# One fold of all layers by tensor_reduce, and side work dealt anew over the blocks of a recommendation tower

## The chip, the cores and the metric

The kernel runs on one core of a Trainium2 chip. The metric is the device time of one execution in microseconds. It comes from runs without a profile; beside them there is one profiled execution, whose trace the rows below are read from.

## The reference

For 1024 samples, 32 embedding tables are looked up (16 values each). The rows `e` of shape [1024, 32, 16] go through three layers of a compressed interaction network; each layer's output is summed over its 16 columns, the three sums and 16 dense features go through a small multilayer network.

```python
x0 = xk = e                                   # [1024, 32, 16]
for W in (W0, W1, W2):                        # [32, 32 or 64, 64]
    xk = relu(einsum('bmd,bhd,mhk->bkd', x0, xk, W))
    outs.append(sum(xk, axis=2))              # 64 sums per layer
z = concatenate(outs, axis=1)                 # [1024, 192]
h = relu(concatenate([z, dense_ctx], axis=1) @ W_top1 + b_top1)   # 208 -> 512
h = relu(h @ W_top2 + b_top2)                 # 512 -> 256
y = h @ W_top3                                # 256 -> 1
```

## The kernel before

**Tiles and blocks.** The samples are cut into 8 tiles of 128, and each tile into two blocks of 8 of the 16 columns d (`k` = 0 and 1), so there are 16 blocks. A block's free axis has N = 8 x 128 = 1024 elements, NH = 512 of them in each of two `side`s. All matmuls are float32.

**A block.** A layer is made of outer products on the vector engine (DVE, some on POOL) and matmuls with the weights (PE) that add up in one PSUM bank per layer, `acc[0]` to `acc[2]`. A product covers 128 x 2048 elements (`product`, L525) and is used up by one pair of PE (`pair`, L965), eight matmul instructions. Layer 1 and layer 2 have eight products each; POOL makes two of layer 1 and one of layer 2 (`pool_l1`, `pool_l2`, L62 to L68), DVE the other six and seven. Layer 0 has two products and a small `extra`, and is made one block ahead: each engine runs layer 1 of the block, then layer 0 of the next one, then layer 2. DVE writes products into five slots (`z_dve`), so it can be at most five ahead of PE. In layer 2 the first product of each half (`first_pair_of_x2`, L540) is made in two pieces, so as to start when half of its input is there.

**Between layers.** ScalarE (ACT) turns a finished bank into the next layer's input: `x1_nat` and `x1_swp` (L729, L736) for layer 1, `x2_nat` and `x2_swp` (L748, L764) for layer 2, each four or eight activations of 512 elements into the banks `xq`, and `x1_pool`, `x2_pool` into `xs` for POOL. `rep` (L775) copies the rows for layer 0.

**Side work of a tile.** The sums over d: after block 0, `set_relu` (L784) writes the relu of each layer's bank into `zrelu[l]`. After block 1, `add_relu` (L559; for layer 2 L594, in the next tile) adds the relu of the second block's bank to it, into `zacc[l]`, [128, 512]. `fold_sums` (L576) adds the 512 columns together in two steps to 128: for layer 0 behind layer 0's products in block 1 (L604), for layers 1 and 2 at the same place in block 0 of the next tile (L602). `sum_d` (L1059) on PE sums the two partition halves with `sel` into the bank `psm`, ACT copies that out (`zsum_out`, L825), and `mlp1`, `mlp2`, `mlp3` on PE alternate with `h1_out`, `h2_out`, `y_out` on ACT. The next tile's embeddings are gathered by POOL, turned by PE (`transpose_half`, through the same bank `psm`), copied by ACT (`move_half`) and written and read back through HBM by SP.

**Order.** Each engine's program is written out by hand: `body(t)` of DVE (L586), ACT (L864), PE (L1131) and SP (L397), POOL's loop over blocks (L505). The engines wait for one another by counting semaphores. In block 0 of tile t PE does `sum_d(t - 1)` in layer 2 behind the fourth pair, and `mlp1(t - 1)` behind the block; in block 1 `mlp2(t - 1)` between layer 0 and layer 2, and `mlp3(t - 1)` in layer 2. ACT's order in block 0, behind the first-tile cases:

```python
x2_nat(t, k); x2_pool(t, k); x2_swp(t, k)
move_half(t + 1, 1)
x1_pool(t, k + 1)
zsum_out(t - 1)
x1_swp(t, k + 1)
set_relu(1, t, 0)
x1_nat(t, k + 1)
set_relu(2, t, 0)
h1_out(t - 1)
rep(t, k + 2)
```

The last block has no layer 0 of a next block in it; `sum_first_two` and `end_last` (L1090, L1100) end it.

Of the kernel before, what the change touches and what calls it, by code (L numbers as in the profile page):

```python
# [35 lines left out]
def cin_tower(nc, dense_t, ids, tables, w0, w1, w2, wt1, bt1, wt2, bt2, wt3, out):  # L36
# [122 lines left out]
    with ExitStack() as ctx:  # L159
# [88 lines left out]
        psm = ps("psm", [P, 512])  # L248
        spread_bank = [xq[0][:, 0:NH], xq[0][:, NH:N], xq[1][:, 0:NH]]
# [274 lines left out]
        def _(dve):  # L524
# [34 lines left out]
            def add_relu(l, t):  # L559
# [3 lines left out]
                if l == 0:  # L563
                    dve.wait_ge(xs_x1_ready, 2 * t + 1)
                    dve.wait_ge(x1_ready[NAT], 2 * t + 2)
                    dve.wait_ge(x1_ready[SWP], 2 * t + 2)
                    if not (isinstance(t, int) and t == 0):
                        dve.wait_ge(z_summed, t)
# [7 lines left out]
            def fold_sums(t, l0, l1):  # L576

                for l in range(l0, l1):
                    dve.wait_ge(zacc_added[l], t + 1)
                for n, width in enumerate((NH // 2, NH // 4)):  # L580
                    if n == 1:
                        dve.wait_ge(zacc_folded, 4 * t + (1 if l0 == 0 else 3))
                    nc.vector.tensor_tensor(zacc_all[:, l0:l1, 0:width], zacc_all[:, l0:l1, 0:width],
                                            zacc_all[:, l0:l1, width:2 * width], ALU.add).then_inc(zacc_folded, 1)

            def body(t):  # L586
                first_tile = isinstance(t, int) and t == 0
                for k in range(2):
                    for i, (v, j) in enumerate(l1_dve(blk(t, k))):
                        cin_pair(1, t, k, v, j, l1_phases(blk(t, k)).index(v))  # L590
                        if k == 0 and i == 1 and first_tile is False:
                            dve.wait_ge(z_used, l2_phase_end(blk(t, -1), SWP) + since(t, PER_TILE))
                            dve.wait_ge(zacc_set[2], t)
                            nc.vector.scalar_tensor_tensor(zacc[2], acc[2][:, :], 0.0, zrelu[2][:, :], ALU.max,  # L594
                                                           ALU.add).then_inc(zacc_added[2], 1)
                        if k == 1 and i == 4:
                            add_relu(0, t)
# [115 lines left out]
        def _(act):  # L713
# [129 lines left out]
            def y_out(t):  # L843
# [3 lines left out]
                nc.scalar.copy(y_row[0:1, :], psm[0:1, 0:P]).then_inc(y_copied, 1)  # L847
# [16 lines left out]
            def body(t):  # L864
                first_tile, last_tile = isinstance(t, int) and t == 0, isinstance(t, int) and t == TILES - 1
                more = not isinstance(t, int) or t + 2 < TILES
                for k in range(2):
# [357 lines left out]
```

## Time and profile before

| | us |
|---|---|
| median of 3 runs | 633.71 |
| lowest and highest of them | 632.41, 636.36 |
| the profiled execution | 631.69 |
| its span, first to last instruction | 629.8 |
| PE busy | 594.6 (94%) |
| DVE busy | 586.1 (93%) |
| POOL busy | 443.4 (70%) |
| ACT busy | 355.6 (56%) |

The profiled execution is one run with the hardware profiler on. Its span leaves out 1.9 us before the first and after the last instruction. Busy time is the time in which an engine has an instruction under way; matmuls are pipelined and their ends are modelled, so a busy PE is not at its peak. A row of a timeline merges instructions of one kind that follow each other; what stands in brackets is the idle time of the engine just before, and which instruction ended it as far as the semaphores tell. Instructions of one engine overlap at their ends, so the distance of two starts says better than a length what an instruction costs.

### The profile page before, as it was taken

To read this page: it belongs to the slowest core of one execution; us is meant where nothing else is said; L and a number is where in the kernel's file an instruction comes from. 1 tells how busy PE (TensorE), PEld (TensorE's weight loads), DVE (VectorE), ACT (ScalarE), POOL (GpSimd) and SP (SyncE) were. 2 spreads that over 40 slices of the span, in tenths; PEclk is the share of its full clock that TensorE was granted. 3 is DMA by queue.
4 is the path that set the end of the run, shared out by engine and by line. 5 is a ranking of instruction groups with operands and counts; after the bars stand their busy time and mean duration, and the time that the engine had idled before them with its cause. 6 is when DMAs were issued, how large, how long until landed. Compare 5 with 4: busy or idle time off the path is not lost.

```text
span 629.8 us, 8924 instructions
## 1 busy us (share of the span) xinstructions
PE 594.6 (94%) x3046; PEld 242.8 (39%) x3046; DVE 586.1 (93%) x398; ACT 355.6 (56%) x665; POOL 443.4 (70%) x305
## 2 busy tenths in 40 slices
PE   4398999999999999999999999999999999999988
PEld 4252332234443353334443353334443354334434
DVE  5659999999999989999999999999999999999873
ACT  0163754729384673829475573829485574829361
POOL 6767887888888884887878887988878460806220
PEclk9679999999999999999999999999999999999999
DMA  7799989994998789695998779795999779690000
GB/s 183 182 236 255 220 239 206 277 212 120 231 242 223 146 235 214 210 215 135 239 230 228 160 225 213 226 219 136 215 208 262 163 236 217 219 216 16 2 0 1
DMA packets 60175, 119.82 MB, mean 190 GB/s; under 512 B 15271, under 2 KB 33734, under 8 KB 60054
## 3 DMA queue, kind: packets, MB, share of 16 engines
q1 hardware_dynamic: 49414, 114.69, 74.3%
q0 software_dynamic: 7584, 1.96, 3.8%
q10 hardware_dynamic: 3152, 2.86, 1.7%
q8 instruction: 13, 0.21, 0.2%
q14 instruction: 12, 0.10, 0.1%
HBM read 115.27 MB, written 5.25 MB: 191 GB/s over the span
## 4 chain that ended last, share of the span: by engine, by line
PE 53%; POOL 21%; DVE 10%; issue 7%; DMA 5%; ACT 2%; SPq 2%; ACTq 0%; DVEq 0%; POOLq 0%
PE acc L968 46%; POOL emb L447 12%; POOL z_pool L472 8%; DVE z_dve L529 8%; PE psm L1071 2%; SPq L426 2%; DMA x0b<-x0t 2%; DMA x_rot<-in_tbl_dram 2%; DMA x0t<-emb_t 2%; PE psm L1079 2%; DVE z_dve L549 1%; PE acc L983 1%; ACT xq L771 1%; PE psm L1086 1%; ACT xs L717 0%
## 5 line engine op out<-in xcount | busy, mean ns | idle before, releaser
L529 DVE TENSOR_TENSOR z_dve<-xq,x0b 128x2048 f32<-128x2048 f32 x179 | 398.9, 2283 | 12.9 <-ACT xq L717 7.5
L968 PE MATMUL acc<-z_dve,w_cin 128*64 128x512 f32 x1688 | 387.2, 596 | 10.6 <-DVE z_dve L529 7.8
L472 POOL TENSOR_TENSOR z_pool<-x0b,xs 128x2048 f32<-128x2048 f32 x45 | 205.3, 4565 | 87.9 <-ACT xs L717 87.4
L447 POOL DMA_INDIRECT emb<-in_tbl_dram,ids_all x224 | 218.5, 975 | 67.9 <-issue 60.5
L968 PEld LDWEIGHTS acc<-z_dve,w_cin 128*64 128x64 f32 x1688 | 127.4, 136 | 231.2 <-issue 166.8
L754 ACT ACTIVATE xq<-acc 64x512 f32<-64x512 f32 x64 | 36.5, 570 | 123.1 <-PE acc L968 122.3
L968 PE MATMUL acc<-z_pool,w_cin 128*64 128x512 f32 x360 | 85.0, 593 | 1.4 <-POOL z_pool L472 1.3
L549 DVE TENSOR_TENSOR z_dve<-xq,x0b 128x1024 f32<-128x1024 f32 x64 | 75.9, 1218 | 6.9 <-ACT xq L754 5.0
L717 ACT ACTIVATE xs<-acc 64x512 f32<-64x512 f32 x124 | 73.4, 592 | 1.7
L771 ACT ACTIVATE xq<-acc 32x512 f32<-32x512 f32 x128 | 72.2, 564 | 1.9
L725 ACT ACTIVATE xq<-acc 32x512 f32<-32x512 f32 x128 | 72.2, 564 | 1.7
L529 DVE TENSOR_TENSOR z_dve<-xq,x_rot 128x2048 f32<-128x2048 f32 x30 | 67.2, 2282 | 0.0
L968 PE MATMUL acc<-z_dve,w_sym 128*64 128x512 f32 x256 | 58.2, 594 | 1.0 <-DVE z_dve L529 1.0
L780 ACT COPY xq<-x_rep 128x512 f32<-128x512 f32 x30 | 16.6, 587 | 70.1 <-DVE z_dve L529 70.1
L968 PEld LDWEIGHTS acc<-z_pool,w_cin 128*64 128x64 f32 x360 | 25.6, 137 | 53.0 <-issue 48.4
L717 ACT ACTIVATE xq<-acc 64x512 f32<-64x512 f32 x64 | 36.5, 570 | 7.1 <-DVE z_dve L529 5.3
L968 PEld LDWEIGHTS acc<-z_dve,w_sym 128*64 128x64 f32 x256 | 18.1, 137 | 38.3 <-issue 34.2
L1019 PE MATMUL acc<-x_rot,z_dve 125*128 125x128 f32 (+1 forms) x38 | 9.9, 426 | 9.7 <-DMA x_rot<-in_tbl_dram 9.7
L983 PEld LDWEIGHTS acc<-z_extra,w_extra 128*64 128x64 f32 x256 | 15.1, 137 | 9.1 <-issue 9.1
L447 POOL DMA_INDIRECT x0b<-in_tbl_dram,ids_all x13 | 12.5, 958 | 6.5 <-issue 3.4
L983 PE MATMUL acc<-z_extra,w_extra 128*64 128x128 f32 x256 | 16.7, 273 | 0.0
L787 ACT ACTIVATE zrelu<-acc 128x512 f32<-128x512 f32 x24 | 14.3, 597 | 0.6
(99 smaller groups left out, 241.7 us busy)
## 6 DMA issues: line engine op xcount, KB each, us to landing
x0b<-x0t SPq DMA_DIRECT2D x120, 512.0 KB, 11.0
x_rot<-x0t SPq DMA_DIRECT2D x60, 512.0 KB, 10.2
x_rep<-x0t SPq DMA_DIRECT2D x15, 512.0 KB, 8.2
x0b<-x0t SPq DMA_DIRECT2D x16, 256.0 KB, 7.6
emb<-in_tbl_dram,ids_all POOLq DMA_INDIRECT x224
x0t<-emb_t SPq DMA_DIRECT2D x28, 128.0 KB
w_cin<-in_L_rec_W_dram SPq DMA_DIRECT2D x16, 64.0 KB, 3.1
x_lo<-x0t SPq DMA_DIRECT2D x15, 64.0 KB
```

The costliest lines, as they stand in the source:

```text
L447: nc.gpsimd.indirect_dma_start(out=rows[:, D * f:D * f + D], out_offset=None, in_=tables[f], in_offset=bass.IndirectOffsetOnAxis(ap=ids_al ...
L472: nc.gpsimd.tensor_tensor(z_pool[:, n % ZP_SLOTS, :, :], x0b[b % 2][:, 2 * j:2 * j + 2, :], xs[l - 1][:, :].unsqueeze(1).broadcast_to([P, ...
L529: nc.vector.tensor_tensor(z_dve[:, base % Z_SLOTS, :, :], in0.unsqueeze(1).broadcast_to([P, 2, N]), in1, ALU.mult).then_inc(z_made, 1)
L549: ins = nc.vector.tensor_tensor(z_dve[:, n % Z_SLOTS, :, columns], bank(k, 3 + v)[:, columns].unsqueeze(1).broadcast_to([P, 2, NH]), x0b[k ...
L717: ins = nc.scalar.activation(out_tile[K * half:K * half + K, NH * side:NH * side + NH], acc[l][K * side:K * side + K, :], ACT.Relu)
L725: ins = nc.scalar.activation(out_tile[Q * r:Q * r + Q, NH * side:NH * side + NH], acc[l][row:row + Q, :], ACT.Relu)
L754: ins = nc.scalar.activation(bank(k, 3)[K * half:K * half + K, NH * side:NH * side + NH], acc[1][K * side:K * side + K, :], ACT.Relu)
L771: ins = nc.scalar.activation(bank(k, 4)[Q * r:Q * r + Q, NH * side:NH * side + NH], acc[1][row:row + Q, :], ACT.Relu)
L780: ins = nc.scalar.copy(bank(k - 1, 2)[:, NH * side:NH * side + NH], x0_rep[:, NH * side:NH * side + NH])
L787: nc.scalar.activation(zrelu[l][:, :], acc[l][:, :], ACT.Relu).then_inc(zacc_set[l], 1)
L968: ins = nc.tensor.matmul(acc[l][K * side:K * side + K, :], weights[c], z[:, c, NH * side:NH * side + NH], start=start and c == 0, stop=sto ...
L983: ins = nc.tensor.matmul(acc[0][K * side:K * side + K, NE * e:NE * e + NE], w_extra[:, EXTRA // 2 * side + e, :], z_extra[:, :], start=Fal ...
```

## The change

Six things are changed.

- The two folds are replaced by one `tensor_reduce` over all three layers, from `zacc` into a new buffer `zfold`, in block 0 of the next tile behind DVE's fifth product of layer 2. `sum_d` reads `zfold`.
- Layer 0's second block gets its own relu on ACT (`set_relu0_odd`, into a new buffer `zrelu0_odd`), and DVE adds two buffers in SBUF (`add_both`) where it added one to the PSUM bank.
- `add_both` stands between layer 0 and layer 2 of block 1, and layer 2's add (L594 before) at that place in block 0.
- On PE, `sum_d` goes behind the seventh pair of layer 2, `mlp1` one block later (between layers 0 and 2 of block 1), `mlp2` and `mlp3` one block later still, into block 0 of the tile after.
- ACT's `zsum_out`, `h1_out`, `h2_out` and `y_out` move with them; the waits that keep the shared bank `psm` in order are set to match, and `y` gets a place of its own in it.
- Tile 1 is taken out of the loop on ACT and PE, since the first `mlp2` now comes in tile 2; the last block takes up what is left.

```diff
+        zrelu0_odd = sb("zrelu0_odd", [P, NH])
+        zfold = sb("zfold", [P, 3, P])
+        y_bank = psm[0:1, 2 * P:3 * P]
...
+            def add_both(t):
+                dve.wait_ge(zacc_set[0], 2 * t + 2)
+                if not (isinstance(t, int) and t == 0):
+                    dve.wait_ge(z_summed, t)
+                nc.vector.tensor_tensor(zacc[0], zrelu[0][:, :], zrelu0_odd[:, :], ALU.add).then_inc(zacc_added[0], 1)
-            def fold_sums(t, l0, l1):
+            def fold_sums(t):
...
-                for n, width in enumerate((NH // 2, NH // 4)):
-                    if n == 1:
-                        dve.wait_ge(zacc_folded, 4 * t + (1 if l0 == 0 else 3))
-                    nc.vector.tensor_tensor(zacc_all[:, l0:l1, 0:width], zacc_all[:, l0:l1, 0:width],
-                                            zacc_all[:, l0:l1, width:2 * width], ALU.add).then_inc(zacc_folded, 1)
+                nc.vector.tensor_reduce(zfold[:, :, :], zacc_all[:, :, :].rearrange("p l (q c) -> p l c q", c=P),
+                                        mybir.AxisListType.X, ALU.add).then_inc(zacc_folded, 1)
...
@@ body of DVE @@
                 for k in range(2):
                     for i, (v, j) in enumerate(l1_dve(blk(t, k))):
                         cin_pair(1, t, k, v, j, l1_phases(blk(t, k)).index(v))
-                        if k == 0 and i == 1 and first_tile is False:
...
-                        if k == 1 and i == 4:
-                            add_relu(0, t)
+                        if is_last(t, k) and i == 5:
+                            add_both(t)
                     if not is_last(t, k):
                         layer0(t, k + 1, bank(k, 2)[:, :])
                     if k == 0 and not first_tile:
-                        fold_sums(t - 1, 1, 3)
-                    if k == 1 and not (isinstance(t, int) and t == TILES - 1):
-                        fold_sums(t, 0, 1)
+                        dve.wait_ge(z_used, l2_phase_end(blk(t, -1), SWP) + since(t, PER_TILE))
+                        dve.wait_ge(zacc_set[2], t)
+                        nc.vector.scalar_tensor_tensor(zacc[2], acc[2][:, :], 0.0, zrelu[2][:, :], ALU.max,
+                                                       ALU.add).then_inc(zacc_added[2], 1)
+                    if k == 1 and not is_last(t, k):
+                        add_both(t)
                     for i, (v, j) in enumerate(l2_dve(blk(t, k))):
...
+                        if k == 0 and i == 4 and not first_tile:
+                            fold_sums(t - 1)
                         if k == 1 and i == 4:
                             add_relu(1, t)
...
             def set_relu(l, t, k):
                 act.wait_ge(*acc_done(l, t, k))
+                if l == 0 and k == 2:
+                    act.wait_ge(zacc_added[0], t + 1)
+            def set_relu0_odd(t):
+                act.wait_ge(*acc_done(0, t, 1))
+                if not (isinstance(t, int) and t == 0):
+                    act.wait_ge(zacc_added[0], t)
+                nc.scalar.activation(zrelu0_odd[:, :], acc[0][:, :], ACT.Relu).then_inc(zacc_set[0], 1)
...
@@ body of ACT @@
+                    if last:
+                        h1_out(t - 1)
                     x2_nat(t, k)
                     x2_pool(t, k)
                     x2_swp(t, k)
                     if k == 0 and not first_tile and not last_tile:
                         move_half(t + 1, 1)
+                    if k == 0 and second_on:
+                        h2_out(t - 2)
+                    if k == 1 and not first_tile and not last:
+                        h1_out(t - 1)
+                    if last:
+                        h2_out(t - 1)
+                        y_out(t - 1)
                     if not last:
                         x1_pool(t, k + 1)
...
-                    if k == 0:
-                        if not first_tile:
-                            zsum_out(t - 1)
-                    elif not first_tile:
-                        h2_out(t - 1)
                     if not last:
                         x1_swp(t, k + 1)
...
-                    if k == 1 and not first_tile:
-                        y_out(t - 1)
                     if not last:
                         x1_nat(t, k + 1)
                     if k == 0:
                         set_relu(2, t, 0)
+                        set_relu0_odd(t)
                         if not first_tile:
-                            h1_out(t - 1)
+                            zsum_out(t - 1)
+                            if second_on:
+                                y_out(t - 2)
...
             def claim(l, t, k):
...
-                if k == 1:
+                if l == 0:
+                    pe.wait_ge(zacc_set[0], 2 * t + k)
+                elif k == 1:
...
@@ body of PE, in layer 1 @@
+                        if is_last(t, k) and i == 2:
+                            pe.wait_ge(y_copied, t - 1)
+                            mlp1(t - 1)
...
-                    if not first_tile:
-                        if k == 0 and not last_tile:
+                    if k == 0 and not first_tile:
...
+                        if second_on:
+                            mlp2(t - 2)
+                        if not last_tile:
                             transpose_half(t + 1, 1)
-                        if k == 1:
-                            mlp2(t - 1)
+                    if k == 1 and not first_tile and not last_tile:
+                        if second_on:
+                            pe.wait_ge(y_copied, t - 1)
+                        mlp1(t - 1)
+                    if is_last(t, k):
+                        mlp2(t - 1)
                     claim(2, t, k)
...
+                        if i == 6 and k == 0 and not first_tile:
+                            if not last_tile:
+                                pe.wait_ge(emb_copied, 2 * (t + 1))
+                            if second_on:
+                                mlp3(t - 2)
+                            sum_d(t - 1)
+                        if is_last(t, k) and i == 6:
                             mlp3(t - 1)
+                            sum_first_two()
-                    if not first_tile:
-                        if k == 0:
-                            mlp1(t - 1)
...
             body(0)
-            with pe.Fori(1, TILES - 2) as t:
+            body(1)
+            with pe.Fori(2, TILES - 2) as t:
                 body(t)
```

## Rows read from the trace of the kernel before

**Rows 1.** The page, part 1: busy time, share of the span and instructions.

```profile
PE 594.6 (94%) x3046; PEld 242.8 (39%) x3046; DVE 586.1 (93%) x398; ACT 355.6 (56%) x665; POOL 443.4 (70%) x305
```

**Rows 2.** Busy us in one tile: length, PE, PEld, DVE, ACT, POOL; clock, DMA.

```profile
300.38:371.04 70.66, 70.40 (x368) 28.40 (x366) 69.84 (x42) 43.63 (x83) 58.73 (x41) 1.00 0.88 207
```

**Rows 3.** Timeline of DVE in that tile: start, length, operation, idle before and releaser.

```profile
300.38 11.08 DVE L529 TENSOR_TENSOR z_dve<-xq,x0b 128x2048 f32<-128x2048 f32 x5 [0.48 <-PE acc L968]
311.38 0.68 DVE L573 SCALAR_TENSOR_TENSOR zacc<-acc,zrelu 128x512 f32<-128x512 f32 x1
...
318.57 0.74 DVE L583 TENSOR_TENSOR zacc<-zacc 128x256 f32<-128x256 f32 x2
319.23 2.35 DVE L549 TENSOR_TENSOR z_dve<-xq,x0b 128x1024 f32<-128x1024 f32 x2
...
327.38 1.23 DVE L549 TENSOR_TENSOR z_dve<-xq,x0b 128x1024 f32<-128x1024 f32 x1 [0.27 <-ACT xq L771]
...
353.89 1.14 DVE L583 TENSOR_TENSOR zacc<-zacc 128x512 f32<-128x512 f32 x2
354.95 2.35 DVE L549 TENSOR_TENSOR z_dve<-xq,x0b 128x1024 f32<-128x1024 f32 x2
...
363.87 6.68 DVE L529 TENSOR_TENSOR z_dve<-xq,x0b 128x2048 f32<-128x2048 f32 x3
371.04 4.49 DVE L529 TENSOR_TENSOR z_dve<-xq,x0b 128x2048 f32<-128x2048 f32 x2 [0.48 <-PE acc L968]
```

**Rows 4.** Timeline of ACT in that tile, columns as in rows 3.

```profile
304.06 1.14 ACT L833 ACTIVATE h<-psm,bt_s 128x128 f32<-128x128 f32 x4 [0.23 <-PE psm L1071]
...
322.74 4.61 ACT L771 ACTIVATE xq<-acc 32x512 f32<-32x512 f32 x8
...
362.75 2.40 ACT L717 ACTIVATE xs<-acc 64x512 f32<-64x512 f32 x4
365.87 0.27 ACT L827 COPY zsum<-psm 128x128 f32<-128x128 f32 x1 [0.73 <-PE psm L1062]
...
366.32 4.59 ACT L725 ACTIVATE xq<-acc 32x512 f32<-32x512 f32 x8
```

**Rows 5.** Timeline of PE: layer 0's pairs, right behind layer 1's last pair.

```profile
317.74 3.60 PE L968 MATMUL acc<-z_dve,w_sym 128*64 128x512 f32 x16
...
352.85 3.60 PE L968 MATMUL acc<-z_dve,w_sym 128*64 128x512 f32 x16
```

**Rows 6.** DVE's instructions grouped by line and shape: count, busy, mean ns of one.

```profile
L698 DVE TENSOR_TENSOR x0b<-x0b 128x512 f32<-128x512 f32 x8 | 7.9, 1059 | 0.0
L583 DVE TENSOR_TENSOR zacc<-zacc 128x256 f32<-128x256 f32 x14 | 5.9, 421 | 0.2
L583 DVE TENSOR_TENSOR zacc<-zacc 128x512 f32<-128x512 f32 x7 | 4.8, 683 | 0.0
...
L652 DVE TENSOR_REDUCE x0b<-z_dve 128x16 f32<-128x160 f32 x9 | 3.4, 412 | 0.0
L652 DVE TENSOR_REDUCE x0b<-z_dve 128x16 f32<-128x128 f32 x10 | 3.1, 356 | 0.0
```

**Rows 7.** Chain that ended last, in order: start, length, piece (eight matmuls a pair).

```profile
302.05 1.98 PE psm L1071 x16
304.03 17.32 PE acc L968 x80
```

**Rows 8.** Timelines of PE and of DVE, in the third tile.

```profile
222.15 1.94 PE L968 MATMUL acc<-z_pool,w_cin 128*64 128x512 f32 x8 [1.33 <-POOL z_pool L472]
...
229.72 11.08 DVE L529 TENSOR_TENSOR z_dve<-xq,x0b 128x2048 f32<-128x2048 f32 x5 [1.98 <-PE acc L968]
```

**Rows 9.** Timelines of DVE and of PE, start of the last block.

```profile
582.97 11.08 DVE L529 TENSOR_TENSOR z_dve<-xq,x0b 128x2048 f32<-128x2048 f32 x5 [0.45 <-issue]
...
586.58 3.65 PE L968 MATMUL acc<-z_dve,w_cin 128*64 128x512 f32 x16
```

More of the change, by code:

```diff
@@ L562, in add_relu @@
                 dve.wait_ge(zacc_set[l], t + 1)
[L563 to L568, printed above, removed]
                 if l == 1:
@@ L574, in add_relu @@
                                                ALU.add).then_inc(zacc_added[l], 1)
-            def fold_sums(t, l0, l1):
-                for l in range(l0, l1):
-                    dve.wait_ge(zacc_added[l], t + 1)
-                for n, width in enumerate((NH // 2, NH // 4)):
-                    if n == 1:
-                        dve.wait_ge(zacc_folded, 4 * t + (1 if l0 == 0 else 3))
-                    nc.vector.tensor_tensor(zacc_all[:, l0:l1, 0:width], zacc_all[:, l0:l1, 0:width],
-                                            zacc_all[:, l0:l1, width:2 * width], ALU.add).then_inc(zacc_folded, 1)
+            def add_both(t):
[4 more added lines that the diff above has]
+            def fold_sums(t):
+                for l in range(3):
+                    dve.wait_ge(zacc_added[l], t + 1)
+                nc.vector.tensor_reduce(zfold[:, :, :], zacc_all[:, :, :].rearrange("p l (q c) -> p l c q", c=P),
+                                        mybir.AxisListType.X, ALU.add).then_inc(zacc_folded, 1)
             def body(t):
@@ L590, in body @@
                         cin_pair(1, t, k, v, j, l1_phases(blk(t, k)).index(v))
-                        if k == 0 and i == 1 and first_tile is False:
[L592 to L595, printed above, removed]
-                        if k == 1 and i == 4:
-                            add_relu(0, t)
+                        if is_last(t, k) and i == 5:
+                            add_both(t)
                     if not is_last(t, k):
@@ L866, in body @@
                 more = not isinstance(t, int) or t + 2 < TILES
+                second_on = not isinstance(t, int) or t >= 2
                 for k in range(2):
@@ L937, in _ @@
             body(0)
-            with act.Fori(1, TILES - 2) as t:
+            body(1)
+            with act.Fori(2, TILES - 2) as t:
                 body(t)
@@ L1059, in sum_d @@
             def sum_d(t):
-                pe.wait_ge(zacc_folded, 4 * (t + 1))
+                pe.wait_ge(zacc_folded, t + 1)
                 for l in range(3):
                     ins = nc.tensor.matmul(psm[K * (l % 2):K * (l % 2) + K, P * (l // 2):P * (l // 2) + P], sel[:, :],
-                                           zacc[l][:, 0:P], start=True, stop=True)
+                                           zfold[:, l, :], start=True, stop=True)
                 ins.then_inc(z_summed, 1)
@@ L1085, in mlp3 @@
                 for c in range(JC2):
-                    ins = nc.tensor.matmul(psm[0:1, 0:P], wt3_s[:, c:c + 1], h2[:, c, :],
+                    ins = nc.tensor.matmul(y_bank, wt3_s[:, c:c + 1], h2[:, c, :],
                                            start=c == 0, stop=c == JC2 - 1)
@@ L1122, in end_last @@
                     pe.wait_ge(h2_part_relu, c + 1)
-                    ins = nc.tensor.matmul(psm[0:1, 0:P], wt3_s[:, c:c + 1], h2[:, c, :], start=c == 0, stop=c == JC2 - 1)
+                    ins = nc.tensor.matmul(y_bank, wt3_s[:, c:c + 1], h2[:, c, :], start=c == 0, stop=c == JC2 - 1)
                 ins.then_inc(y_done, 1)
@@ L1133, in body @@
                 more = not isinstance(t, int) or t + 2 < TILES
+                second_on = not isinstance(t, int) or t >= 2
                 for k in range(2):
@@ L1152, in body @@
                             transpose_half(1, 1)
-                        if i == 3 and k == 0 and not first_tile:
-                            if not last_tile:
-                                pe.wait_ge(emb_copied, 2 * (t + 1))
-                            sum_d(t - 1)
                         if i == 4 and k == 1 and more:
@@ L1160, in body @@
                             else:
-                                pe.wait_ge(h2_relu, t)
+                                pe.wait_ge(h1_relu, JC1 * t)
                             transpose_half(t + 2, 0)
-                        if i == 6 and k == 1 and not first_tile:
-                            if more:
-                                pe.wait_ge(emb_copied, 2 * (t + 1) + 1)
-                            mlp3(t - 1)
-                            if last_tile:
-                                sum_first_two()
-                    if not first_tile:
-                        if k == 0:
-                            mlp1(t - 1)
-                        else:
-                            pe.wait_ge(y_copied, t)
-                    elif k == 1:
-                        pe.wait_ge(emb_copied, 3)
+                        if i == 6 and k == 0 and not first_tile:
+                            if not last_tile:
+                                pe.wait_ge(emb_copied, 2 * (t + 1))
[3 more added lines that the diff above has]
+                        if is_last(t, k) and i == 6:
+                            mlp3(t - 1)
+                            sum_first_two()
+                    if is_last(t, k):
+                        pe.wait_ge(y_copied, t)
             pe.wait_ge(ident_ready, 1)
@@ L1193, in _ @@
             body(0)
-            with pe.Fori(1, TILES - 2) as t:
+            body(1)
+            with pe.Fori(2, TILES - 2) as t:
                 body(t)
```

5 lines of the change are left out of this document (3 added, 2 removed).

## The prediction

> **What bounds the kernel now.** I read the page first. Matmul and VectorE (DVE) are busy 94% and 93% of the span [rows 1], so no single engine is plainly the limit, and the average says nothing about where time is lost. So I took the timeline of one tile in the loop, from DVE's restart at 300.38 to the same restart at 371.04: the period is 70.66 us, and in it DVE is busy 69.84 and PE 70.40 [rows 2, 3]. The reader should see two engines that are both all but full, so a microsecond added to either is a microsecond per tile, and a wait of either is the only slack there is.
>
> DVE's rows show its waits [rows 3]. From 300.38 to 311.38 five products start, 2.20 each. The add at 311.38 and three products end at 318.57, so an add takes 0.59. The fold of layer 0 takes 0.66 (318.57 to 319.23), the fold of layers 1 and 2 1.06 (353.89 to 354.95). From 354.95 to 363.87 lie two split products and two whole ones, so a split product takes 2.26; three more products end the seven of layer 2, 15.52 in all. A block is thus 6 + 2 products (17.6) and 15.52; two blocks, three adds and both folds are 66.24 + 1.77 + 1.72 = 69.73. The other 0.93 of the period are two waits. One, 0.57, ends at 371.04: 363.87 + 6.60 = 370.47. The page puts it down to PE, but the product after it reads what ScalarE (ACT) writes in L725, and those eight writes ran from 366.32 to 370.91; they stood behind zsum_out at 365.87, which had idled 0.73 for PE's sum_d [rows 4]. So this wait is a side step in ACT's queue. The other, 0.36, ends at 327.38: 319.23 + 2.26 + 4.40 + 1.13 = 327.02. There DVE waits for the second half of x2_swp, which ends 9.64 us after PE has finished layer 1 (317.74) [rows 3, 4, 5].
>
> **The change, part by part.** *Waits taken away.* zsum_out moves behind both x1 spreads and set_relu(2), so L725 follows x1_pool at once and ends about 0.9 us earlier in that block. The 0.57 goes. What is late next there: nothing, as DVE reaches that point later (below).
>
> *DVE's work.* Removed per tile: one add out of PSUM (0.59) and two folds of two instructions each (0.66 + 1.06): 2.31. Added: one add of 512 elements out of SBUF, 0.60 (the fold row of that size takes 683 ns, the add out of PSUM about as long, both overlapped by some 0.08), and one tensor_reduce of 3 x 128 sums of four, 1536 elements read, each 128 elements (512 bytes) from the one before. The trace has no reduce of that size. The nearest rows are the reduces of L652, whose reads step by 16 elements: 356 ns for 128 elements and 412 for 160, that is 1.75 ns an element on a fixed 132. L698, a tensor_tensor that steps by 64 elements, takes 1059 ns for 512, and a contiguous one of 512 takes 683; contiguous adds go from 421 (256 elements) to 683, which is 1.02 ns an element [rows 6]. So a stepping read costs about 1.75 ns an element at steps of 16 and of 64 alike. Upper value: 132 + 1536 x 1.75 = 2820 ns, 2.75 us once the overlap is taken off. Lower value, at the contiguous pace: 160 + 1536 x 1.02 = 1730 ns, 1.65 us. I take 2.75, since both stepping rows agree and this read steps too. The net is 0.60 + 2.75 - 2.31 = +1.04 us of DVE per tile; DVE's own work becomes 70.77.
>
> The Trainium skill, VectorE: DVE Perf Modes, section on the perf-mode tier table, gives tensor_reduce the 1x mode, and with that page's formula for a 1x fp32 operation, (N + 151) / 0.96, an estimate for 1536 elements is 1.76 us, near my lower value: a rule that would make the change a gain. The Trainium skill, Advanced Engine Details and Errata, section SBUF Cachelines, says on the other side that SBUF reads want two hits on a 16-byte line and pay where each access is on another line; the trace agrees with this second rule, at 1.75 against 1.02 ns.
>
> *What stays as a wait.* The fold between layer 0 and layer 2 used to cover PE's lag. Counted from DVE's start of a block, PE cannot begin its second pair before DVE's second product at 4.40, and seven pairs of 1.732 follow (17.32 for ten) [rows 7], so layer 1 is done at 16.55 at the earliest. The second half of x2_swp is there 9.64 later, at 26.19. DVE comes to it at 17.6 + 0.6 + 2.26 + 4.40 + 1.13 = 25.99. So both blocks now wait 0.2 us, 0.42 a tile, where one waited 0.36. The first half is there 1.49 after layer 1 (317.74 to 319.23, no wait in that row), at 18.04, and DVE arrives at 18.2: no wait, 0.16 to spare.
>
> The period becomes 70.77 + 0.42 = 71.2, or +0.54 per tile. PE, at most 70.40 a tile, no longer sets it: the same matmuls are only moved. During the reduce PE runs out of products for about 0.6 us, which this slack pays.
>
> *Steps that move at no cost.* PE's mlp1, mlp2, mlp3 and sum_d go to other places, of the same length; mlp1 and mlp2 take 1.98 each. In each block the matmul added between layers 0 and 2 delays only pairs that DVE has ready. sum_d waits for the fold, which is queued ahead of the product that PE takes just before it. PE's claim of acc0 now waits for set_relu0_odd, which ACT reaches about 4 us into the second block, where PE asks at 16.6; ACT's set_relu(0, t, 2) waits for add_both, done at 18.2, and is reached at 34.5. ACT gains one activation of 0.60, in a queue busy some 44 of 71 us. SP waits for h1_done before it loads the dense rows and, behind them, the next x0b; mlp1 ends near 23, and those x0b loads wait for the end of layer 2 at 34.5 anyway. y_out's DMA goes out a block later, with nothing behind it but rep, which waits for DVE till 8.8. POOL's queue is not touched; its inputs xs come when they did. The most delicate: h1_out, 1.14 us, now stands ahead of x1_pool (2.40) and x1_swp (4.59) in the second block [rows 4]. With 0.1 for gaps and 0.13 to reach DVE, x1_swp is ready at 16.55 + 9.6 + 1.17 + 2.43 + 4.62 + 0.13 = 34.5; DVE needs it at 34.3 + 0.2 = 34.5. I cost it at nothing; without that margin it costs what it is late.
>
> *Front.* In tile 0 there is no reduce: -0.65. Tile 1: +1.04, less 0.93 of waits, plus about 0.25, is +0.36. First block of tile 2: reduce for fold +1.69, waits -0.57 and +0.36: +1.48. Together +1.2. But DVE stood 1.98 instead of 0.48 before 229.72, as PE had waited 1.33 for POOL's product at 222.15 [rows 8], and POOL had been running gathers without a pause; these 1.5 us cover the 1.2. Front: -0.3.
>
> *Tail.* From 229.72 to 582.97 are five periods: 5 x 0.54 = +2.7. In the last block mlp1 used to run before PE's layer 1 (which began at 586.58, 3.61 after DVE) and now runs inside it. PE's layer 1 ended 3.61 + 8 x 1.732 = 17.47 after DVE's start; now 16.55 + 1.98 = 18.53 [rows 7, 9]. Everything behind waits for that, so +1.1. Moving layer 0's add behind the last product of layer 1 gains nothing, as PE, not DVE, is last there.
>
> **Sum:** -0.3 + 2.7 + 1.1 = +3.5 us. The profiled execution took 631.69 (span 629.8, 1.9 around it), which gives 635.2. The median of the runs shown is 633.71, 2.0 above the profiled one, and gives 637.2. I forecast the middle, 636.2, and count the rivals from the middle 632.7 too.
>
> **Rivals.** *B, the reduce runs at the contiguous pace* (the first rule above, as a mechanism: one element a cycle whatever the step). DVE needs 69.67 and 0.42 of waits, 70.1; PE's 70.40 bounds it from the other side, so the period falls by 0.26 to 0.56, five times. Front -1.0 (POOL's wait shrinks only by what POOL gains), tail +1.1: in all -1.2 to -2.7, about 630.7. For it: the contiguous rows and the tier table; against it: L652 and L698, both at 1.75.
>
> *C, slower by over 1%: the read price grows with the step.* If 512 bytes cost twice the 1.75, the reduce takes 5.4 us and all seven tiles that hold it pay 2.65 more: +3.5 + 18.5 = +22, about 655. It decides from 3.15 us for the reduce (about 2.0 ns an element), since 7 x 0.4 on top of 3.5 is 1%. For it: no row reads that far apart. Against it: from 16 to 64 elements the price did not move.
>
> *D, x1_swp becomes the new wait* in the second block behind h1_out, since its margin is nil. If it is 0.4 late, six tiles pay 2.4: about 638.6. For it: the sum above; against it: gaps of ACT are some 20 ns, so I may have put them too high.
>
> **How the numbers follow.** I give my forecast 0.56, B 0.20, D 0.11 and C 0.13. The forecast's own range is 633.5 to 638.5 (the base is open by 2.0, tail and waits by one each). The range must reach down to B and up to D with the base's 2.0: 630 to 641; C is left out with parts of the others. Some 1%, 6.3 us, is what a measurement of this kernel can tell from no change. Faster by that needs B with all waits gone besides: 0.04. Slower is C and a little of D: 0.18. Within 1%: 0.78.
>
> **What would show it.** The reduce's row: 2.8 us (forecast), 1.7 (B), over 3.1 (C). The idle time before DVE's product at the start of the second block gone; waits of about 0.1 to 0.3 for L771 in both blocks; the period 71.2. No wait for L725 at the start of a first block (D if there is). No wait for POOL near 222, and PE's idle time per tile rising to about 1 us. The last block's x2_nat starting 1.1 later against DVE's start. The forecast is wrong if the period is under 70.7 or over 71.7.

## The result, and the profile after

The changed kernel takes 637.11 us (median of 13 runs, 635.09 to 639.25); the kernel before took 632.45 in the 13 runs beside them (631.31 to 636.36). The ratio is 1.007, with a 95% interval of 1.0053 to 1.0087: 4.7 us slower, where 636.2 was forecast. The profiled execution took 637.0 us with a span of 635.2, against 631.69 and 629.8 before; the rest of this section accounts for these 5.4 us of span.

The groups of DVE's instructions, by line and shape (count, busy us, mean ns of one, idle time before them and its releaser), of the changed kernel, answer to [rows 6]. L584 is the reduce, L578 add_both, L600 the add of layer 2, L552 the split product:

```profile
L552 DVE TENSOR_TENSOR z_dve<-xq,x0b 128x1024 f32<-128x1024 f32 x64 | 76.6, 1222 | 9.5 <-ACT xq L755 6.6 <-ACT xq L772 2.9
L584 DVE TENSOR_REDUCE zfold<-zacc 128x384 f32<-128x1536 f32 x7 | 20.0, 2861 | 0.0
L578 DVE TENSOR_TENSOR zacc<-zrelu,zrelu_odd 128x512 f32<-128x512 f32 x8 | 5.5, 686 | 0.0
L600 DVE SCALAR_TENSOR_TENSOR zacc<-acc,zrelu 128x512 f32<-128x512 f32 x7 | 4.8, 684 | 0.0
```

The reduce takes 2.86 us, seven times. One period of the loop, cut from reduce to reduce, answers to [rows 2] (length, busy time of PE, PEld, DVE, ACT and POOL, granted clock, DMA share, GB/s):

```profile
294.40:365.75 71.35, 70.28 (x368) 27.18 (x366) 70.95 (x40) 43.64 (x84) 59.05 (x41) 1.00 0.84 206
```

Against 70.66 before, the period grew by 0.69; PE's busy time hardly moved (70.40 before), DVE's rose by 1.11. The timeline of DVE in that period answers to [rows 3] (start, length, operation, count, idle before and releaser):

```profile
294.40 2.85 DVE L584 TENSOR_REDUCE zfold<-zacc 128x384 f32<-128x1536 f32 x1
297.16 17.68 DVE L532 TENSOR_TENSOR z_dve<-xq,x0b 128x2048 f32<-128x2048 f32 x8
...
326.39 1.23 DVE L552 TENSOR_TENSOR z_dve<-xq,x0b 128x1024 f32<-128x1024 f32 x1
327.81 1.23 DVE L552 TENSOR_TENSOR z_dve<-xq,x0b 128x1024 f32<-128x1024 f32 x1 [0.18 <-ACT xq L772]
...
360.98 1.22 DVE L552 TENSOR_TENSOR z_dve<-xq,x0b 128x1024 f32<-128x1024 f32 x1
362.41 1.23 DVE L552 TENSOR_TENSOR z_dve<-xq,x0b 128x1024 f32<-128x1024 f32 x1 [0.22 <-ACT xq L772]
```

The eight products at 297.16 run from layer 2 of one block into the next without a stop: the 0.57 behind zsum_out is gone, and nothing waits for x1_swp. What stays are the two waits for the second half of x2_swp. A half-size product takes 1.13 to the next start, so the waits are 327.81 - 326.39 - 1.13 = 0.29 and 362.41 - 360.98 - 1.13 = 0.30, together 0.59; DVE's own work is 71.35 - 0.59 = 70.76.

The front. The block that began at 229.72 before begins at 225.81 + 2 x 2.20 = 230.21 now (225.81 is where the last two products of the block ahead of it start): 0.49 later. 0.13 of that was there already when DVE began layer 2 of tile 0's first block (69.66, before 69.53), ahead of the first instruction on DVE that the change touches. The timeline of PE in tile 1, behind the first reduce, and the stretch of its long pair in the windows:

```profile
156.35 3.42 PE L987 MATMUL acc<-z_dve,w_cin 128*64 128x512 f32 x8 [2.63 <-DVE z_dve L532]
```

```profile
156.40:159.60 3.20, 3.20 (x8) 0.95 (x10) 3.20 (x2) 1.00 (x2) 3.04 (x2) 0.53 1.04 278
```

PE stood 2.63 us for a product, and then worked at a granted clock of 0.53, close to the lower of its two levels (1.2 of 2.4 GHz), so a pair of eight matmuls took 3.42 instead of 1.94.

The tail. In the last block, on DVE's timeline:

```profile
582.62 17.66 DVE L532 TENSOR_TENSOR z_dve<-xq,x0b 128x2048 f32<-128x2048 f32 x8
...
607.24 2.36 DVE L552 TENSOR_TENSOR z_dve<-xq,x0b 128x1024 f32<-128x1024 f32 x2 [6.36 <-ACT xq L755]
```

The block starts at 582.62 + 4.40 = 587.02 (582.97 before), so five periods took 356.81 instead of 353.25: +3.56. x2_nat of that block, on ACT's timeline before and then after:

```profile
600.58 2.33 ACT L754 ACTIVATE xq<-acc 64x512 f32<-64x512 f32 x4 [12.75 <-PE acc L968]
```

```profile
605.96 2.33 ACT L755 ACTIVATE xq<-acc 64x512 f32<-64x512 f32 x4 [7.60 <-PE acc L987]
```

It starts 18.94 behind DVE's start of the block now; before it was 600.58 - 582.97 = 17.61: +1.33. Front, periods and tail are 0.49 + 3.56 + 1.33 = 5.38, the whole difference.

### The profile page after: what moved, and what is told of

It is laid out like the page before. It is cut to its first block, busy times and chain, and to the rows that moved or that the text cites. A ratio compares the mean times of both kernels' runs of the same rounds, so it can differ in the third digit from the quotient of the medians.

```text
span 635.2 us, 8849 instructions
## 1 busy us (share of the span) xinstructions
PE 594.4 (94%) x3046; PEld 239.5 (38%) x3046; DVE 594.1 (94%) x377; ACT 356.5 (56%) x673; POOL 444.0 (70%) x305
## 3 DMA queue, kind: packets, MB, share of 16 engines
q10 hardware_dynamic: 3152, 2.86, 1.6%
HBM read 115.27 MB, written 5.25 MB: 190 GB/s over the span
## 4 chain that ended last, share of the span: by engine, by line
PE 44%; DVE 19%; issue 13%; ACT 12%; POOL 4%; DMA 4%; SPq 2%; DVEq 0%; ACTq 0%; POOLq 0%
PE acc L987 40%; DVE z_dve L532 15%; ACT xq L772 5%; ACT xs L718 4%; POOL z_pool L475 3%; DVE zfold L584 2%; PE psm L1090 2%; ACT xq L755 2%; DMA x0b<-x0t 2%; SPq L429 2%; DMA x_rot<-in_tbl_dram 2%; POOL emb L450 1%; DMA x0t<-emb_t 1%; ACT xq L726 1%; PE acc L1002 1%
## 5 line engine op out<-in xcount | busy, mean ns | idle before, releaser
L475 POOL TENSOR_TENSOR z_pool<-x0b,xs 128x2048 f32<-128x2048 f32 x45 | 205.3, 4565 | 90.4 <-ACT xs L718 89.9
L450 POOL DMA_INDIRECT emb<-in_tbl_dram,ids_all x224 | 219.0, 978 | 69.0 <-issue 61.1
L987 PEld LDWEIGHTS acc<-z_dve,w_cin 128*64 128x64 f32 x1688 | 122.9, 137 | 249.8 <-issue 182.8
L552 DVE TENSOR_TENSOR z_dve<-xq,x0b 128x1024 f32<-128x1024 f32 x64 | 76.6, 1222 | 9.5 <-ACT xq L755 6.6
L584 DVE TENSOR_REDUCE zfold<-zacc 128x384 f32<-128x1536 f32 x7 | 20.0, 2861 | 0.0
L450 POOL DMA_INDIRECT x0b<-in_tbl_dram,ids_all x13 | 12.4, 958 | 6.6 <-issue 3.4
```

The source lines that it names most:

```text
L450: nc.gpsimd.indirect_dma_start(out=rows[:, D * f:D * f + D], out_offset=None, in_=tables[f], in_offset=bass.IndirectOffsetOnAxis(ap=ids_al ...
L475: nc.gpsimd.tensor_tensor(z_pool[:, n % ZP_SLOTS, :, :], x0b[b % 2][:, 2 * j:2 * j + 2, :], xs[l - 1][:, :].unsqueeze(1).broadcast_to([P, ...
L552: ins = nc.vector.tensor_tensor(z_dve[:, n % Z_SLOTS, :, columns], bank(k, 3 + v)[:, columns].unsqueeze(1).broadcast_to([P, 2, NH]), x0b[k ...
L584: nc.vector.tensor_reduce(zfold[:, :, :], zacc_all[:, :, :].rearrange("p l (q c) -> p l c q", c=P), mybir.AxisListType.X, ALU.add).then_in ...
L987: ins = nc.tensor.matmul(acc[l][K * side:K * side + K, :], weights[c], z[:, c, NH * side:NH * side + NH], start=start and c == 0, stop=sto ...
```

## The experiments

Theory A is the prediction's: the reduce pays for its stepping read on DVE, which together with PE sets the period; the dealing anew gives less back than that. The rivals: the late place of the reduce costs (PE runs dry), the new matmuls cost by their places, or the read's step is not the price.

**1. The read made adjacent.** The reduce sums four neighbours instead of four elements 128 apart (it leaves out the right grouping of columns; the same 1536 elements are read).

```diff
-nc.vector.tensor_reduce(zfold, zacc_all.rearrange("p l (q c) -> p l c q", c=P), X, ALU.add)
+nc.vector.tensor_reduce(zfold, zacc_all.rearrange("p l (c q) -> p l c q", c=P), X, ALU.add)
```

> The changed kernel with the reduce kept at its place and size, but reading four adjacent elements for each sum instead of four that lie 512 bytes apart, so it sums the wrong columns (the output is not the reference's). Theory A (the step of the read is the price): the reduce takes 1.7 to 1.8 us instead of 2.86, the period falls to 70.3 to 70.5, the time to 630 to 632 us. Theory C (a reduce costs about 1.75 ns an element whatever it reads): it still takes 2.86 us and the time stays at 637 us.

Measured: 629.66 us, ratio to before 0.996 (0.9941 to 0.9979). The reduce's group and, from DVE's timeline, two of them:

```profile
L584 DVE TENSOR_REDUCE zfold<-zacc 128x384 f32<-128x1536 f32 x7 | 12.2, 1743 | 0.0
```

```profile
292.36 1.74 DVE L584 TENSOR_REDUCE zfold<-zacc 128x384 f32<-128x1536 f32 x1
...
362.57 1.74 DVE L584 TENSOR_REDUCE zfold<-zacc 128x384 f32<-128x1536 f32 x1
```

1.12 us less for each reduce, a period of 70.21, 1.14 less, and 7.4 us less in all (7.7 in the spans) for seven reduces (7 x 1.12 = 7.8). The step of the read is the price, and each microsecond of it counts nearly in full. With a contiguous read the change would have been a small gain, if the layout for that read came for nothing; experiment 7 shows that it does not.

**2. The reduce alone.** The kernel before, with both folds replaced by one reduce ahead of layer 2 and nothing dealt anew.

```diff
                     if k == 0 and not first_tile:
-                        fold_sums(t - 1, 1, 3)
-                    if k == 1 and not (isinstance(t, int) and t == TILES - 1):
-                        fold_sums(t, 0, 1)
+                        fold_sums(t - 1)
```

> The kernel before with the reduce alone: both folds are replaced by one tensor_reduce of all layers where the fold of layers 1 and 2 stood, between layer 0 and layer 2 of block 0; nothing else is moved. Theory A (DVE's work sets the period): DVE's work rises by 1.04 per tile as in the changed kernel, the wait behind zsum_out (0.57) is covered because DVE comes later, the period is about 71.0, and with the tail as before the time is 634 to 636 us. Theory B (the moved steps do the harm): about as fast as before, 632 to 633 us. Theory D (the moved steps help, and take back part of what the reduce costs): over 637 us.

Measured: 641.98 us, ratio 1.0154 (1.0129 to 1.0179), a miss: 634 to 636 was expected, as I had taken it that the reduce covers the wait behind zsum_out; over 637 stood there for the case that the moved steps help. DVE's timeline:

```profile
302.32 11.08 DVE L530 TENSOR_TENSOR z_dve<-xq,x0b 128x2048 f32<-128x2048 f32 x5 [0.48 <-PE acc L964]
...
321.08 2.40 DVE L550 TENSOR_TENSOR z_dve<-xq,x0b 128x1024 f32<-128x1024 f32 x2 [0.49 <-ACT xq L750]
...
355.83 2.84 DVE L581 TENSOR_REDUCE zfold<-zacc 128x384 f32<-128x1536 f32 x1
...
374.67 2.29 DVE L530 TENSOR_TENSOR z_dve<-xq,x0b 128x2048 f32<-128x2048 f32 x1 [0.48 <-PE acc L964]
```

The wait at the block's start is the same 0.48 as in [rows 3]. sum_d stands in PE's queue behind pairs of DVE's layer 2, which the reduce delays too, so the wait moves along (this is read from the order of the queues; no run tests it by itself). And block 1, without its fold, now waits 0.49 for x2_nat. The period is 72.35. So the dealing anew of the change is worth 641.98 - 637.11 = 4.9 us, and 6.8 against the kernel of experiment 3, which has the reduce at the same place as this one; it was not the change's cost but what kept it small.

**3. The reduce ahead of layer 2**, in the changed kernel, right behind the add of layer 2's sums:

```diff
                         nc.vector.scalar_tensor_tensor(zacc[2], acc[2], ...)
+                        fold_sums(t - 1)
...
-                        if k == 0 and i == 4 and not first_tile:
-                            fold_sums(t - 1)
```

> The changed kernel with the reduce moved to the front of layer 2 in block 0, right behind layer 2's add of the tile before, so that DVE is busy while PE and ACT finish layer 1's output. Theory A (the waits for L772 are there because nothing covers them any more): the wait of 0.3 in block 0 goes, the one of block 1 stays, PE no longer runs dry by 0.9 behind the sixth pair, the period falls to about 71.05 and the time by some 2 us, to 635 us. Rival (the place of the reduce does not matter, since PE then runs dry at the first pairs of layer 2 instead): 637 us.

Measured: 635.21 us, ratio 1.0051 (1.0032 to 1.007), 1.9 less than the change as made; the two intervals overlap. DVE's timeline in the block that holds the reduce:

```profile
351.89 0.68 DVE L600 SCALAR_TENSOR_TENSOR zacc<-acc,zrelu 128x512 f32<-128x512 f32 x1
352.71 2.88 DVE L584 TENSOR_REDUCE zfold<-zacc 128x384 f32<-128x1536 f32 x1
...
362.16 2.34 DVE L552 TENSOR_TENSOR z_dve<-xq,x0b 128x1024 f32<-128x1024 f32 x2
```

The split products at 362.16 run through: the reduce stands where ACT's x2_swp is awaited anyway, and this block's 0.3 goes. But the reduce now begins 0.82 behind the start of the add, where an add takes 0.60: 0.22 is lost, as the reduce waits for the sums that this add writes. The period, from the reduce at 281.44 to this one, is 71.27 instead of 71.35, where 71.05 was expected. The reduce is still 2.9 us of work, so the place is worth little and the size much.

**4. Two contiguous adds in the reduce's place** (768 and 384 elements, instead of one instruction over 1536).

```diff
-nc.vector.tensor_reduce(zfold, zacc_all.rearrange(...), X, ALU.add)
+nc.vector.tensor_tensor(zacc_all[:, :, 0:2 * P], zacc_all[:, :, 0:2 * P], zacc_all[:, :, 2 * P:4 * P], ALU.add)
+nc.vector.tensor_tensor(zfold, zacc_all[:, :, 0:P], zacc_all[:, :, P:2 * P], ALU.add)
```

> The changed kernel with one thing put back: the fold of all layers, at its new place behind the fifth product of layer 2, is made by two contiguous adds (768 and 384 elements) instead of one tensor_reduce. Theory A (the stepping read of the reduce, 2.86 us, is what slows the changed kernel): the two adds take about 1.4 us together, DVE's own work falls by 1.3 per tile, and the period of the loop falls from 71.35 to between 70.05 (waits stay at 0.56) and 70.4 (PE becomes the limit). The time falls by 6 to 8 us against the changed kernel, to 629 to 631 us, at or a little under the kernel before. Theory B (the moved side steps and the waits for L772 are what slows it): the waits grow into the room, the period stays over 71, and the time stays at 635 or more.

Measured: 647.72 us, ratio 1.0247 (1.022 to 1.0274): the largest miss. Five tiles behaved as expected, and the last two did not. DVE's timeline, one fold of the loop and the one after it:

```profile
431.54 0.95 DVE L584 TENSOR_TENSOR zacc<-zacc 128x768 f32<-128x768 f32 x1
432.52 0.56 DVE L587 TENSOR_TENSOR zfold<-zacc 128x384 f32<-128x384 f32 x1
...
501.57 5.25 DVE L584 TENSOR_TENSOR zacc<-zacc 128x768 f32<-128x768 f32 x1
506.86 4.73 DVE L587 TENSOR_TENSOR zfold<-zacc 128x384 f32<-128x384 f32 x1
```

POOL's timeline of the same kernel around both (L475 is POOL's product, L450 a gather):

```profile
430.86 0.94 POOL L450 DMA_INDIRECT emb<-in_tbl_dram,ids_all  x1 [0.30 <-issue]
...
434.56 4.57 POOL L475 TENSOR_TENSOR z_pool<-x0b,xs 128x2048 f32<-128x2048 f32 x1
...
501.48 9.70 POOL L475 TENSOR_TENSOR z_pool<-x0b,xs 128x2048 f32<-128x2048 f32 x2 [3.27 <-ACT xs L721]
```

The adds at 431.54 fall among gathers, as in all of the first five folds. In the last two no gather is left, and POOL begins two products back to back at 501.48, 0.09 before the add. Each of the two adds then lasts about as long as one of POOL's products, and so do those of the last fold (4.98 and 4.73). The changed kernel's reduce falls beside the same pair of products and is not held. Its DVE and its POOL timelines:

```profile
508.44 2.90 DVE L584 TENSOR_REDUCE zfold<-zacc 128x384 f32<-128x1536 f32 x1
```

```profile
508.35 9.06 POOL L475 TENSOR_TENSOR z_pool<-x0b,xs 128x2048 f32<-128x2048 f32 x2 [3.27 <-ACT xs L718]
```

So an add of two SBUF operands stands while POOL multiplies, and an instruction with one SBUF operand does not. POOL loses by it too: its pair took 9.70 beside the adds and 9.06 beside the reduce. DVE's products take one operand from PSUM, which is why the loop shows nothing of this. The Trainium skill, SBUF — State Buffer, section Who interferes with whom, says just this: VectorE and GpSimd share one port pair under an exclusive lock, a VectorE instruction with two SBUF inputs contends with GpSimd's reads, and tensor_reduce on trn2 never does; the trace agrees, with 5.25 and 4.73 against 2.90.

**5. The same adds, early in the last two tiles only.** This tests that reading: five folds stay late, and two go ahead of layer 2.

```diff
+late = isinstance(t, int) and t >= TILES - 2
+if k == 0 and late:
+    fold_sums(t - 1)
-if k == 0 and i == 4 and not first_tile:
+if k == 0 and i == 4 and not first_tile and not late:
```

> The two contiguous adds stay behind the fifth product of layer 2 in five tiles and go ahead of layer 2 in the last two, where they took 5.25 + 4.73 and 4.98 + 4.73 us beside POOL's two products. Theory (a two-input add is held while POOL multiplies; the place itself is free): all fourteen adds take about 0.95 and 0.56, so (9.98 - 1.51) + (9.71 - 1.51) = 16.7 us go, and up to 2 more of what followed from them; span 645.7 - 16.7 to 18.7 = 627 to 629, time 629 to 631. Rival (the late place costs by itself, in PE's waits or in ACT's queue, and the long adds only stood in time that was lost anyway): the five other tiles are untouched, so the time stays above 640.

Measured: 627.92 us, ratio 0.9929 (0.9907 to 0.995), span 626.3. The adds' groups:

```profile
L584 DVE TENSOR_TENSOR zacc<-zacc 128x768 f32<-128x768 f32 x7 | 6.7, 952 | 0.3
L587 DVE TENSOR_TENSOR zfold<-zacc 128x384 f32<-128x384 f32 x7 | 3.9, 558 | 0.2
```

None is held, and 19.4 us of span go where 16.7 to 18.7 were expected. The rest is what followed from the held adds in experiment 4, on PE's timeline there:

```profile
513.85 3.38 PE L990 MATMUL acc<-z_dve,w_cin 128*64 128x512 f32 x8 [8.12 <-DVE z_dve L532]
```

PE stood 8.12 us behind the held adds, and its next pair took 3.38 instead of 1.94 (8.07 and 3.68 in the last tile). The late place did not cost the time that experiment 4 lost.

**6. The two adds ahead of layer 2 in every tile** (the edits of 3 and 4 together).

> The changed kernel with the fold made by two contiguous adds, and both of them ahead of layer 2 in block 0, where POOL runs none of its products in any tile (in the first try, behind the fifth product, the adds of the last two tiles lay beside POOL's products and took 5.25 and 4.73 us instead of 0.95 and 0.56). Theory A' (an add with two inputs in SBUF is held while POOL multiplies out of SBUF; the stepping read is the price of the reduce): all fourteen adds take 0.95 and 0.56 us, DVE's work is 69.5 per tile, the wait for L772 in block 0 is covered, the period is 69.8 to 70.3, the time 627 to 629.5 us, under the kernel before. Rival (the adds of the last two tiles are held for another reason, such as the end of the loop): 640 us or more. Rival (PE's work becomes the limit with its waits): 630 to 632 us.

Measured: 628.41 us, ratio 0.9942 (0.9923 to 0.9962). This and 5 beat both kernels, by 0.6 and 0.7% against before; their intervals overlap, so they aren't told apart. The fold now takes 1.5 us a tile instead of 2.75, and no add is held. One period from fold to fold, columns as in [rows 2]:

```profile
282.22:352.18 69.96, 69.96 (x370) 27.31 (x368) 69.61 (x40) 43.64 (x84) 59.47 (x40) 1.00 0.87 209
```

**7. The step moved from the read to the writes.** The three adds write zacc with a step of four elements, so that the reduce, with the right sums, reads neighbours.

```diff
-nc.vector.tensor_tensor(zacc[0], zrelu[0][:, :], zrelu0_odd[:, :], ALU.add)
+nc.vector.tensor_tensor(zacc[0].rearrange("p (c q) -> p q c", c=P), by_column(zrelu[0]), by_column(zrelu0_odd), ALU.add)
```

> The changed kernel with the steps moved from the reduce's reads to the adds' writes: the three adds of a tile write zacc so that the four elements of a sum lie side by side (each write 16 bytes from the one before), and the reduce reads adjacent elements; the sums are the right ones. Theory A with a free stepping write: adds stay at 0.69, the reduce takes 1.74, the period is 70.3, the time 629.7 us as with the adjacent reduce alone. Rival (writes pay for the step as reads do, 0.73 ns an element): each add takes 1.05 us, so 1.1 us of the 1.1 gained per tile is given back, and the time is 636 to 637 us.

Measured: 633.28 us, ratio 1.001 (0.9995 to 1.0026), between the two expectations. The groups of the reduce, of add_both, of layer 2's add and of the split product (L780 is x2_swp):

```profile
L592 DVE TENSOR_REDUCE zfold<-zacc 128x384 f32<-128x1536 f32 x7 | 12.1, 1735 | 0.0
L586 DVE TENSOR_TENSOR zacc<-zrelu,zrelu_odd 128x512 f32<-128x512 f32 x8 | 8.5, 1058 | 0.0
L608 DVE SCALAR_TENSOR_TENSOR zacc<-acc,zrelu 128x512 f32<-128x512 f32 x7 | 7.6, 1085 | 0.0
L552 DVE TENSOR_TENSOR z_dve<-xq,x0b 128x1024 f32<-128x1024 f32 x64 | 75.4, 1212 | 8.1 <-ACT xq L763 7.2 <-ACT xq L780 0.9
```

The reduce saves 1.13, and the adds go from 0.69 to about 1.06 to 1.09 each: a write that steps pays too, about 0.75 ns an element (400 of 512). Three adds give back 1.2, as much as the reduce saved. The time still falls by 3.8 us: the idle time that x2_swp ends falls from 2.9 us to 0.9, as two of the longer adds stand ahead of layer 2, where DVE came too early for ACT. The period, from the reduce at 294.88 to the one at 365.57, is 70.69, and no product in it waits for x2_swp.

**8. PE kept busy in tile 1.** Two useless matmuls of 128x512 between layers 0 and 2 of tile 1's first block, where mlp2 stands in later tiles.

```diff
 if second_on: mlp2(t - 2)
+if not second_on: keep_warm(2)
```

> The changed kernel with two matmuls of no use (128 x 512 each) between layer 0 and layer 2 in block 0 of tile 1, where later tiles have mlp2. In the changed kernel PE stood 2.63 us there behind the reduce, and the granted clock was 0.53 in the next 3.2 us, so that one pair took 3.42 instead of 1.94. Theory (the fall of the clock behind that idle time is what the front lost against the forecast): PE stands under 1.2 us there, the clock stays at 1.00, and DVE's start of the second block of tile 2, 230.21 in the changed kernel, comes 0.4 to 0.8 earlier; the time falls by as much, about 636.5, which the rounds can hardly tell. Rival (the front lost its time elsewhere): the start stays within 0.2 of 230.2.

Measured: 636.54 us, ratio 1.007 (1.0044 to 1.0096), span 633.9. By the median alone that is no difference from the change as made; the trace shows the mechanism. PE's timeline and the window of 156.40 to 159.60 in this kernel:

```profile
155.67 1.94 PE L987 MATMUL acc<-z_dve,w_cin 128*64 128x512 f32 x8 [1.02 <-DVE z_dve L532]
```

```profile
156.40:159.60 3.20, 3.20 (x20) 1.13 (x16) 3.20 (x2) 1.67 (x3) 2.74 (x3) 1.00 0.96 285
```

PE stands 1.02 instead of 2.63, the granted clock stays at 1.00, and the pair takes 1.94. What that is worth shows from the reduce of tile 1 to that of tile 2, in the changed kernel and then in this one (columns as in [rows 2]):

```profile
151.25:223.06 71.81, 69.18 (x356) 32.05 (x354) 71.09 (x40) 43.00 (x82) 61.15 (x44) 0.98 0.92 205
```

```profile
150.57:221.88 71.31, 69.77 (x364) 26.45 (x362) 70.94 (x40) 42.99 (x82) 61.37 (x44) 1.00 0.89 207
```

It takes 71.31 instead of 71.81, so 0.5 is gained, within the 0.4 to 0.8 that was expected. The block that began at 230.21 begins at 224.62 + 4.40 = 229.02, 1.2 earlier, but the two matmuls did not bring 0.7 of this: this execution was 0.68 ahead in tile 0 already, at DVE's layer 2 of the first block (68.98 for 69.66).

**9. The last block's mlp1 cut.** Three quarters of the last block's mlp1 left out (their part of the output with them).

> The changed kernel with three quarters of mlp1 of tile 6 left out in the last block (h1 of that tile is then not the reference's), to price mlp1 inside layer 1 there: 1.49 us of matmuls less. Theory (PE's layer 1 is the last to end in that block, and all behind it waits): layer 1 ends 17.3 instead of 18.73 after DVE's start of the block, and the execution ends 1.3 to 1.5 us earlier. Rival (DVE's products or ACT are the limit there): no change.

One run: 635.48 us, span 633.6. DVE's first row of layer 2 in the last block:

```profile
605.69 2.36 DVE L552 TENSOR_TENSOR z_dve<-xq,x0b 128x1024 f32<-128x1024 f32 x2 [5.02 <-ACT xq L755]
```

DVE's wait for x2_nat falls from 6.36 to 5.02, by 1.34, for 1.49 us of matmuls left out: mlp1 in that place is paid for nearly in full.

## Why the prediction was right or wrong

**The reduce's price: right.** 2.82 us was worked out from rows that step by 16 and 64 elements; 2.86 was measured. Experiment 1 shows that the step, not the instruction, is the price, as the prediction said: 1.74 adjacent, 2.86 stepping. Rival B's price (1.73 from the contiguous rows) is the adjacent reduce, and its outcome, "about 630.7", is near what that kernel takes, 629.66. So only the step decided between forecast and B. Rival C's growth with distance is excluded. One thing in B was wrong: it took PE's 70.40 for a floor of the period. It is none, as the period is 70.21 in experiment 1, and 69.96 in experiment 6, where PE is busy all the time.

**The work on DVE and the wait that went: right.** 70.77 forecast, 70.76 measured; add_both was put at 0.60 and takes 0.59 from start to start (319.14 to 319.73). The 0.57 went because of the new order, which experiment 2 shows from the other side: with the reduce alone a wait of this kind stays.

**The waits for x2_swp: mis-sized.** "both blocks now wait 0.2 us, 0.42 a tile": they wait 0.29 and 0.30. The term that was too small is "layer 1 is done at 16.55 at the earliest", taken as what happens (its own terms, 4.40 + 7 x 1.732, give 16.52). On PE's timeline layer 0 begins right behind layer 1:

```profile
318.17 3.60 PE L987 MATMUL acc<-z_dve,w_sym 128*64 128x512 f32 x16
```

That is 16.61 behind DVE's start of the block (297.16 + 4.40 = 301.56), and 16.63 in the other block. The 9.64 from there to the second half of x2_swp came out as forecast, and DVE arrived 0.03 and 0.02 earlier. The two together are 0.17 too low a tile, which is all by which the period (71.35) exceeds the 71.2.

**No wait for x1_swp (against rival D): right.** The margin that was costed at nothing held: the products run through.

**The front: wrong.** -0.3 was forecast, +0.49 measured, 0.8 more, of which 0.13 lay ahead of the change. The step that failed is "During the reduce PE runs out of products for about 0.6 us, which this slack pays". In the loop PE stands 0.94 there:

```profile
370.84 1.94 PE L987 MATMUL acc<-z_dve,w_cin 128*64 128x512 f32 x8 [0.94 <-DVE z_dve L532]
```

In tile 1, where no mlp2 stands in PE's queue between layers 0 and 2 yet, 2.63, and the clock falls behind it. The forecast assumed for the front the queue of the loop. Experiment 8 prices this: with the clock at 1.00, that stretch of the front takes 0.5 less. The last 0.2 of the difference stays open. The wait for POOL's product near 222 did go, as forecast: PE's eight matmuls with POOL's product start at 221.89 without one.

**The tail: right, a little low.** +1.1 forecast, +1.33 measured; experiment 9 gives 1.34 back for three quarters of mlp1. The forecast let PE's layer 1 end 18.53 behind DVE's start; with x2_nat at 18.94 right behind it, it ended some 0.3 later.

So the forecast time came 0.9 below the measured median. That it came so near is in part luck: the base was 0.25 too high (632.7 for 632.45) and the sum 1.2 too low (3.5 for 4.7 in the medians); in the spans the sum is 1.9 too low, 0.8 of it from the front, 0.9 from the periods and 0.2 from the tail. What the prediction did not ask is what else could fold four parts. Two contiguous adds take 1.5 us where the reduce takes 2.75, provided that they do not meet POOL's products.

## What to carry to other kernels

Read a reduction's access pattern before its instruction count: one instruction that steps can cost more than four that do not, and the step costs on the write side as well. When work is moved or replaced in a steady loop, go through the first and last tiles by themselves, because the work that covers a wait, keeps PE busy or keeps POOL away from DVE's operands may be missing there. An instruction with two SBUF operands needs a place in which POOL does not multiply.

## What the runs showed of the hardware that was not expected

- A contiguous add of 768 elements with two SBUF operands took 0.95 us among POOL's gathers, and 5.25 and 4.98 beside POOL's products; the add of 384 took 0.56 or 4.73. The one-operand reduce took 2.83 to 2.90 everywhere.
- Adds whose write steps by 16 bytes took 1.06 to 1.09 us instead of 0.69.
- After PE had stood 2.63 us, its granted clock was 0.53 in the next 3.2 us; after 1.02 in the same place it was 1.00.
